# An attention and recurrence pipeline with its step reordered on every engine

## The edit

Every engine's step gets another order, and the recurrent scan, its decays, the hidden rows and the logits form a stage "scan" of their own, one step after "rec" and in the same step as "route", so the number of steps stays 38. q and k are projected, turned and split first in a step; k is stored right after q, and the nine loads stand together behind both stores. The gates' projections and the sum of gates move to the middle of a step. Most new functions (`query`, `forget`, `hidden` and so on) hold the old lines, unchanged.

```diff
--- before.py
+++ after.py
@@ -53,7 +53,7 @@
 PARTS = 4
 
 
-STAGES = {"y": 0, "qk": 1, "max": 2, "att": 3, "out": 4, "rec": 5, "route": 6}
+STAGES = {"y": 0, "qk": 1, "max": 2, "att": 3, "out": 4, "rec": 5, "scan": 6, "route": 6}
 DEPTH = max(STAGES.values())
 STEPS = NB + DEPTH
 LOOP_FROM, LOOP_TO = DEPTH + 2, NB
@@ -63,10 +63,11 @@
 V_STEPS = 37
 
 
-JOBS = [("f", "rec"), ("i", "rec"), ("q", "qk"), ("pv3", "out"), ("tr0", "out"), ("tr1", "out"),
-        ("k", "qk"), ("pv0", "att"), ("h", "rec"), ("v", "max"), ("aro", "out"), ("pv1", "att"),
-        ("pv2", "att"), ("rank", "route"), ("wo", "out"), ("x1", "rec"), (None, None), ("hid", "rec"),
-        ("lg", "rec"), ("mt", "max")]
+JOBS = [("q", "qk"), ("k", "qk"), ("pv3", "out"), ("tr0", "out"), ("tr1", "out"), ("f", "rec"),
+        ("pv0", "att"), ("i", "rec"), ("hid", "scan"), ("lg", "scan"), ("pv1", "att"), ("v", "max"),
+        ("aro", "out"), ("pv2", "att"), ("h", "rec"), ("rank", "route"), ("wo", "out"), ("x1", "rec"),
+        (None, None), ("mt", "max")]
+
...
@@ -430,6 +441,12 @@
                     sp.wait_ge(v_q.sem, v_q.of(b))
                     sp.dma_start(q_parts.rearrange("x p t -> p x t"),
                                  q_split[:].rearrange("p c (a t) -> p (c a) t", a=2)).then_inc(q_stored.sems[b.par], 16)
+                    sp.wait_ge(v_k.sem, v_k.of(b))
+                    sp.dma_start(k_parts.rearrange("x p t -> p x t"),
+                                 k_split[:].rearrange("p c (a t) -> p (c a) t", a=2)).then_inc(k_stored.sems[b.par], 16)
+
+            def load_rows(b):
+                if b.there:
 
                     if b.has(2):
                         sp.wait_ge(pe_st.sem, pe_st.of(b.back(2)))
@@ -442,24 +459,14 @@
                         sp.dma_start(
                             q_rows[row:row + n, b.par].rearrange("p h t -> p (h t)"), qv[0:n, :]).then_inc(rows_loaded.sems[b.par], 16)
                         row += n
-                if a.there:
-
-                    if a.has(1):
...
-                                 k_split[:].rearrange("p c (a t) -> p (c a) t", a=2)).then_inc(k_stored.sems[b.par], 16)
                     sp.wait_ge(k_stored.sems[b.par], k_stored.of(b))
                     kv = k_parts.rearrange("x (i h) t -> (x i) (h t)", h=NH)
                     for n, part in enumerate((0, 0, 0, 1, 1, 2)):
                         sp.dma_start(
                             k_rows[n * HD:n * HD + HD, b.par].rearrange("p h t -> p (h t)"),
                             kv[part * HD:part * HD + HD, :]).then_inc(rows_loaded.sems[b.par], 16)
+
+            def load_max(m):
                 if m.there:
 
                     if m.has(2):
...
+            def step(s):
+                a, b, m, c, d = (s.batch(n) for n in ("y", "qk", "max", "out", "rec"))
+                load_x(a)
+                load_residual(c)
+                store_parts(b)
+                load_rows(b)
+                load_max(m)
+                store_x1(d)
 
             def step_and_weights(s):
...
+            def step(s):
+                b, m, c, d, e = (s.batch(n) for n in ("qk", "max", "out", "rec", "route"))
+                rope_q(b)
+                rope_k(b)
+                rope_outputs(c)
+                normal_gates(d)
+                rope_values(m)
+                if s.i is None and s.offset == NB - 1 + STAGES["rec"]:
+
...
             pool.wait_ge(gate_in, GATE_CONSTS)
...
+            def step(s):
+                b, a, c, d, z, e = (s.batch(n) for n in ("qk", "att", "out", "rec", "scan", "route"))
+                retention(z)
+                query(b)
+                key(b)
+                exp(a, 0)
+                outputs(c, 3)
+                exp(a, 1)
+                decays(z)
+                exp(a, 2)
+                forget(d)
+                admit(d)
+                exp(a, 3)
+                outputs(a, 0)
+                hidden_rows(z)
+                exp(a, 4)
+                exp(a, 5)
+                outputs(a, 1)
+                exp(a, 6)
+                exp(a, 7)
+                turned_outputs(c)
+                second_share(e)
+                outputs(a, 2)
+                residual_rows(d)
...
+            def step(s):
+                y_, b, m, c, d, z, e = (s.batch(n) for n in ("y", "qk", "max", "out", "rec", "scan", "route"))
+                row_max(m, 0)
+                cumulate(z)
+                row_max(m, 1)
+                row_max(m, 2)
+                normalise(c)
+                row_max(m, 3)
+                if b.there:
+                    split(b, q_rope, q_split, g_q, q_stored, v_q)
+                row_max(m, 4)
+                hidden(z)
+                row_max(m, 5)
+                if b.there:
+                    split(b, k_rope, k_split, g_k, k_stored, v_k)
+                row_max(m, 6)
+                take_logits(z)
+                row_max(m, 7)
+                top_two(e)
+                row_max(m, 8)
+                gate_sum(d)
+                row_max(m, 9)
+                gate_sum_more(d)
+                take_values(m)
+                row_max(m, 10)
+                scaled_inputs(y_)
+                row_max(m, 11)
+                take_ranks(e)
+                row_max(m, 12)
+                new_info(d)
+                row_max(m, 13)
+                residual(c)
+                row_max(m, 14)
+                row_max(m, 15)
+                split_maxima(m)
+                max_rows(m)
+                places(e)
+
             all_steps(v, step, [(steps, V_STEPS * UNROLL)])
...
@@ -1271,7 +1382,7 @@
                     last.then_inc(pe["mt"].sem, 1)
 
             def logits(s):
-                d = s.batch("rec")
+                d = s.batch("scan")
                 if d.there:
                     for free, value in bank_free(s, "lg"):
                         pe_.wait_ge(free, value)
@@ -1282,60 +1393,60 @@
                     last.then_inc(pe["lg"].sem, 1)
 
             def step(s):
-                b, c, d = (s.batch(n) for n in ("qk", "out", "rec"))
+                b, c, d, z = (s.batch(n) for n in ("qk", "out", "rec", "scan"))
                 x1_of, y_of = (lambda z: x1[:, z.par]), (lambda z: y[:, z.par])
+                if b.there:
+                    pe_.wait_ge(v_y.sem, v_y.of(b))
+                project(s, "q", "qk", wq, y_of)
+                max_scores(s, 0)
+                project(s, "k", "qk", wk, y_of)
+                max_scores(s, 1)
+                scores(s, 0)
+                max_scores(s, 2)
+                scores(s, 1)
+                outputs(s, 3, "out")
+                max_scores(s, 3)
+                turn_outputs(s)
+                scores(s, 2)
+                max_scores(s, 4)
                 if d.there:
                     pe_.wait_ge(v_x1.sem, v_x1.of(d))
                 project(s, "f", "rec", wf, x1_of)
-                max_scores(s, 0)
-                project(s, "i", "rec", wi, x1_of)
-                max_scores(s, 1)
-                if b.there:
-                    pe_.wait_ge(v_y.sem, v_y.of(b))
-                project(s, "q", "qk", wq, y_of)
-                scores(s, 0)
-                max_scores(s, 2)
-                max_scores(s, 3)
-                outputs(s, 3, "out")
-                scores(s, 1)
-                turn_outputs(s)
-                scores(s, 2)
-                max_scores(s, 4)
                 max_scores(s, 5)
-                project(s, "k", "qk", wk, y_of)
                 scores(s, 3)
                 outputs(s, 0, "att")
                 max_scores(s, 6)
-                project(s, "h", "rec", wh, x1_of)
+                project(s, "i", "rec", wi, x1_of)
                 scores(s, 4)
                 max_scores(s, 7)
+                if z.there:
+
+                    pe_.wait_ge(v_hid.sem, v_hid.of(z))
+                turn(s, "hid", "scan", lambda z: hid)
+                logits(s)
+                scores(s, 5)
+                outputs(s, 1, "att")
+                max_scores(s, 8)
                 values(s)
-                max_scores(s, 8)
                 max_scores(s, 9)
-                scores(s, 5)
+                scores(s, 6)
+                scores(s, 7)
+                max_scores(s, 10)
                 if c.there:
                     pe_.wait_ge(g_o.sem, g_o.of(c))
                 turn(s, "aro", "out", lambda z: o_rope)
-                scores(s, 6)
-                max_scores(s, 10)
-                outputs(s, 1, "att")
-                scores(s, 7)
                 outputs(s, 2, "att")
                 max_scores(s, 11)
+                project(s, "h", "rec", wh, x1_of)
+                max_scores(s, 12)
                 ranks(s)
-                max_scores(s, 12)
                 if c.there:
                     pe_.wait_ge(a_at.sem, a_at.of(c))
                 project(s, "wo", "out", wo, lambda z: o_T)
                 max_scores(s, 13)
+                max_scores(s, 14)
+                max_scores(s, 15)
                 turn(s, "x1", "rec", x1_of)
```

(111 more changed lines are left out.)

## The program it belongs to

```python
a_in = x + inverse_haar(gate * haar(x))        # gate from cond_1024: a scale per batch and feature
q, k, v = rope(a_in @ Wq.T + bq), rope(a_in @ Wk.T + bk), rope(a_in @ Wv.T + bv)   # 16 heads of 16
probs = softmax(q @ k.T / sqrt(16))
x1 = x + (rope(probs @ v, -rope) @ Wo.T + bo)  # 32 batches of 256 tokens, 256 features
f, i = sigmoid(x1 @ W_f.T + b_f), sigmoid(x1 @ W_i.T + b_i)
f, i = f / (f + i + 1e-8), i / (f + i + 1e-8)
lc = cumsum(log(f + 1e-8))
hidden = cumsum(exp(lc[-1] - shifted(lc)) * i * (x1 @ W_h.T + b_h)) + exp(lc) * cond_1024
w, e = top_2(softmax(hidden @ gate_w))         # 8 experts, weights made to sum to 1
out = x1 + sum(w * expert_ffn(hidden, e))      # silu(h @ Wg) * (h @ Wu) @ Wd
```

## Where the time went without the edit

| | |
|---|---|
| time, median of 3 | 2385.01 us (2381.1 to 2385.56) |
| profiled execution, span | 2377.8 us |
| busy: PE, DVE, ACT, POOL | 78%, 65%, 36%, 42% of the span |
| chain that ended last | PE 45%, DVE 20%, DMA 15% |
| of it, DMA of k | k_parts<-stage_mem 7%, scores_mem<-k_parts 7% |
| busy from 800 to 1000 us: PE, DVE, ACT, POOL | 154.03, 164.17, 94.71, 105.76 us of 200 |

### Its profile

The page is one execution under the profiler, slowest core; times in us unless marked ns, Lnnn a source line. Parts: engine busy times, 40 slices in busy tenths (PEclk is TensorE's granted clock), DMA queues, the critical chain, the costliest instruction groups (busy, mean ns, idle before and its releaser), DMA issues.

```text
span 2377.8 us, 39115 instructions
## 1 busy us (share of the span) xinstructions
PE 1859.0 (78%) x10528; PEld 1362.3 (57%) x10529; DVE 1551.9 (65%) x3315; ACT 863.2 (36%) x1320; POOL 987.0 (42%) x849
## 2 busy tenths in 40 slices
PE   3487777777777777777777777608999999999998
PEld 2254545554555555455555544406777777777776
DVE  3578788788878878887887887583433343343343
ACT  1154444454444445444444545532122112112211
POOL 2363554455355445535544553252222222222222
PEclk9698888897888888788888879759999999999999
DMA  4435434423433342343334233411233223223222
GB/s 127 94 81 111 109 70 83 99 63 70 98 84 70 86 94 65 69 94 88 69 82 98 65 70 71 174 52 33 48 50 50 48 48 50 48 48 50 48 48 43
DMA packets 138383, 175.14 MB, mean 74 GB/s; under 512 B 15024, under 2 KB 125872, under 8 KB 130224
## 3 DMA queue, kind: packets, MB, share of 16 engines
q1 hardware_dynamic: 112560, 138.53, 25.8%
q0 software_dynamic: 25728, 35.67, 8.6%
HBM read 103.02 MB, written 70.59 MB: 73 GB/s over the span
## 4 chain that ended last, share of the span: by engine, by line
PE 45%; DVE 20%; DMA 15%; issue 7%; SPq 4%; ACT 3%; DVEq 0%; POOLq 0%; ACTq 0%; POOL 0%
PE ps_job L1390 10%; PE ps_st L1359 8%; PE ps_st L1373 7%; DMA k_parts<-stage_mem 7%; DMA scores_mem<-k_parts 7%; PE ps_job L1159 6%; DVE stage_mem L805 4%; PE ps_st L1204 3%; PE ps_job L1186 3%; DVE mx L836 2%; PE ps_sm L1220 2%; SPq L460 2%; PE ps_sm L1368 2%; DVE r_b L862 2%; DVE stage_mem L847 2%
## 5 line engine op out<-in xcount | busy, mean ns | idle before, releaser
L836 DVE TENSOR_REDUCE mx<-ps_sm 128x2 f32<-128x512 f32 x512 | 337.6, 679 | 239.1 <-PE ps_sm L1220 190.0
L1220 PE MATMUL ps_sm<-scores_mem 96*128 96x256 bf16 x1024 | 211.1, 303 | 304.2 <-DVE mx L836 201.2
L633 POOL DMA_INDIRECT out_rows<-ysb,xb x136 | 212.0, 1559 | 566.2 <-DVE ysb L1125 534.5
L673 ACT ACTIVATE att_mem<-ps_st 128x1024 f32<-128x1024 f32 x256 | 259.5, 1030 | 213.7 <-PE ps_st L1204 143.2
L609 POOL DMA_INDIRECT sorted_rows<-hrow,slots x128 | 126.3, 987 | 493.7 <-issue 300.1
L1103 DVE CAST xb_T<-ps_sm 128x256 fp32r<-128x256 f32 x136 | 57.7, 425 | 412.0 <-PE ps_sm L1382 412.0
L1220 PEld LDWEIGHTS ps_sm<-scores_mem 96*128 96x128 bf16 x1024 | 91.2, 105 | 399.2 <-DVE mx L836 229.2
L791 ACT COPY gu_T<-ps_sm 128x512 f32<-128x512 f32 x136 | 79.9, 587 | 607.1 <-PE ps_sm L1368 607.1
L1390 PE MATMUL ps_job<-wd_all,gu_T 128*128 x1088 | 265.7, 387 | 21.9 <-issue 20.6
L1159 PE MATMUL ps_job<-mid_mem 128*128 128x256 f32 x768 | 255.9, 493 | 5.5 <-DVE att_mem L805 2.0
L1390 PEld LDWEIGHTS ps_job<-wd_all,gu_T 128*128 128x128 f32 x1088 | 195.7, 190 | 60.8 <-issue 38.4
(11 more groups left out here) (161 smaller groups left out, 3599.2 us busy)
## 6 DMA issues: line engine op xcount, KB each, us to landing
scores_mem<-k_parts SPq DMA_DIRECT2D x192, 128.0 KB, 4.5
xb<-sorted_rows SPq DMA_DIRECT2D x136, 136.0 KB, 2.1
q_parts<-stage_mem SPq DMA_DIRECT2D x32, 384.0 KB, 2.7
scores_mem<-q_parts SPq DMA_DIRECT2D x32, 384.0 KB, 4.5
k_parts<-stage_mem SPq DMA_DIRECT2D x32, 384.0 KB, 6.0
stage_mem<-in_xT SPq DMA_DIRECT2D x32, 256.0 KB, 5.5
scores_mem<-q_parts SPq DMA_DIRECT2D x32, 256.0 KB, 5.3
mid_mem<-in_xT SPq DMA_DIRECT2D x32, 256.0 KB, 5.3
```

The costliest lines, as they stand in the source:

```text
L633: pool.indirect_dma_start(out=out, out_offset=bass.IndirectOffsetOnAxis(ap=xb[:, n.par, ROW_ID:ROW_ID + 1].bitcast(U32), axis=0), in_=ysb[ ...
L673: act.activation(probs[:, at:at + 2], ps_st[u % 2][:], ACT.Exp, scale=SCALE).then_inc(a_exp.sem, 1)
L836: v.tensor_reduce(mx[:, :, h], ps_sm[h % 2][:], AX.X, ALU.max).then_inc(v_max.sem, 1)
L1220: last = pe_.matmul(ps_sm[h % 2][:, c], q_rows[0:SPLIT_ROWS, b.par, h, c * P:c * P + P], k_rows[0:SPLIT_ROWS, b.par, h], start=True, stop= ...
```

## On the chip

Run time went up by 4.5%.

The changed kernel took 2490.04 us (2484.48 to 2495.46) against 2383.06 us before: ratio 1.0451, interval 1.0422 to 1.048. It is 107 us slower.

What follows compares the result with a forecast made beforehand. The prediction took a loop through memory (split, store and loads of k, next first scores) to bound the attention steps, with no engine as the bound. Its sum was 2385 - 130 + 10 = 2265 us, range 2200 to 2330 us.

Steps and rivals of the forecast that it cites:

- The second hand-over: Output projection needs VectorE's new_info before writing its bank; VectorE was forecast to wait about 1.99 us, plus 0.4 for scores.
- a loop through memory: Attention steps: k's split, store (6.34 us) and loads, then next first scores, close the 47.66 us step; the change removes it.
- VectorE's 39.1 us of work: Attention step: VectorE, busy 164.17 of 200 us, has 39.1 us of work, which becomes the step's floor.
- 4.4 us of VectorE's waits: Attention step: about 4.4 us of VectorE idle expected on top of its 39.1 us of work.
- The named ones: VectorE's forecast waits: 1.99 us for the output projection, 0.4 for scores, about 2 for maxima's rows and alternating buffers.
- a step would take 43.5 us: Attention steps: 43.5 us instead of 47.66, saving 4.2 us in some 31 steps, 130 us in all.
- its slower case: New waits between engines lengthen the step to 49 us, with 10 us at the end: about 2437 us; slower had chance 0.06.
- the last step would take 10 us more: Last step, which held routing alone, also gets the last scan and logits: 10 us added back, an estimate.
- The way to the other side: Kernel ends slower if new waits between engines exceed the 8.6 us by which a step exceeds VectorE's work; chance 0.06.

## Review

### Why the prediction was wrong

The forecast was 2265 us, in a range of 2200 to 2330 us, with a chance of 0.06 for slower; the time was 2490.04 us, 4.5% over the kernel before.

**Main cause.** The new order closed a step by two hand-overs between engines. In the old order they cost next to nothing: from 400 to 1300 us VectorE had no wait for GpSimd there, and TensorE 1.1 us in all for `new_info`. First, GpSimd's scatter of the routed batch, last in its step in both orders, now stands in the way of q, which is projected first in a step: q was ready at 785.22 us and was turned only from 790.06 us on. Second, the output projection's bank comes free only with VectorE's `new_info` (the projection h times the input gate), late in the step. With the scatter moved one step later alone, a step fell from 48.03 to 45.82 us (2430.46 us in all); with `new_info` taken two row maxima earlier alone, to 46.22 us (2432.06 us). With both, and the last outputs of attention earlier as well, it fell to 44.00 us and the kernel took 2354.35 us, 0.9832 of the kernel before, with the rest of the change in place. The last outputs alone did nothing (48.02 us a step). The second hand-over was in the forecast, the first was not.

**That a loop through memory (split of k, store, loads, the next step's first scores) closed the step before: right, but it was worth less.** After the change TensorE waits for no load of k from 400 to 1300 us. With k alone moved right behind q (projection, turning, split and store), and nothing of the gates, the scan and the logits changed, the kernel took 2336.41 us, 0.9755 of the kernel before, and a step 43.96 us against 45.13. So this part of the change is good for about 2.5%, and the rest of it (q first in a step, another order of gates, scan and logits) cost that and more. With the hand-overs gone, the 44.00 us of a step are no less than with k's move alone: the rest of the new order gained nothing in the step that these times could show.

**That VectorE's 39.1 us of work would then be the floor: right in size.** It was busy 37.1 us of a step in the changed kernel, from 400 to 1300 us. Before, it was 38.1 us there: the 39.1 came from the busy share of 200 us times one long step.

**That 4.4 us of VectorE's waits would stand on top: this step failed.** The changed kernel has 11.1 us of them a step. The named ones came to 4.3 us, but not in their parts, so that this agreement is luck: VectorE waits 56.1 / 18.1 = 3.1 us behind the output projection, where 2.4 were expected, and 1.2 us for the other scores and the maxima's rows, where 2 were expected. Not named were 6.7 us: for the turned outputs of attention, 47.0 / 18.1 = 2.6 us; for the ranks of the routing, 1.5 us; for q from GpSimd, 1.5 us; for the logits, 1.1 us. Of these, the one for GpSimd is on the loop that sets the step, since the step fell by 2.21 us with the scatter moved away. The forecast went through VectorE's order and TensorE's and put nothing down for GpSimd, which was busy 105.76 of 200 us before. The place of the turning of q behind four scatters (785.21 to 790.03 us) wasn't in it.

**That a step would take 43.5 us, from 47.66: wrong in two ways.** It took 48.03 us on average. Even with the three edits together it stayed at 44.00 us, and VectorE still waited 5.2 us a step. And the 47.66 us came from one pair of steps; over 31 steps the kernel before takes 45.13 us, so the gain to be had was 47.66 - 45.13 = 2.5 us a step less than the sum said. For the same reason its slower case, 49 us a step, gave only 2437 us, where 48.03 us a step took 2490.04.

**That the last step would take 10 us more: right in kind.** The stretch from the last maxima to the first expert matmul grew by 14.1 us, of the 104.8 us by which the traced execution was longer. It grew by 11 to 15 us in every kernel with the scan one step later, and by 1.2 us in the one that moves k alone.

**The way to the other side** that was named, new waits over 8.6 us, is what happened; it was given too small a chance, since the waits were counted along VectorE and TensorE and not along all engines.

**Left open.** How much of the scatter's 2.21 us is the start of the split and how much is which of VectorE's operations run beside GpSimd's, and TensorE's clock behind its wait (both below), wasn't separated. VectorE's total work a step was no smaller with the scatter later (723.31 / 19.2 = 37.6 us against 37.1). What the last outputs are worth once the scatter is gone wasn't either.

### What to carry to other kernels

When a change takes a long transfer off the path, the next bound can be the loop over all the engines' orders and not the fullest engine: walk it once through every engine, also the half idle ones, and ask what each stands behind. An operation that ends one step late (a scatter, a table) must not stand ahead of the operation that starts the next step. A wait counts only if none behind it on the same engine would end at the same time: with the 47.0 us of waits for the turned outputs cut to 20.1 alone, the wait for GpSimd grew from 26.5 to 48.7 us and the step stayed as it was.

### What the runs showed of the hardware

TensorE's wait cost more than the wait. After 4.79 us without work the projection of the input gate took 3.62 us at a granted clock of 0.50, that is 1.2 GHz; with the scatter later the wait was 1.64 us, and the same eight matmuls took 1.89 us at 1.00, 2.4 GHz. This holds beyond the one step: from 400 to 1300 us that projection took 3.19 to 3.62 us each of 19 times in the changed kernel, and 1.89 us in 15 of 19 with the scatter later. So a part of what the scatter's place cost may be the clock's; no run separates it. The windows over just these projections, first in the changed kernel, then with the scatter later:

```profile
799.68:803.70 4.02, 4.02 (x11) 3.00 (x12) 3.83 (x4) 0.00 (x0) 3.94 (x3) 0.50 0.34 98
```

```profile
806.73:808.62 1.89, 1.89 (x12) 1.57 (x11) 1.70 (x4) 0.00 (x0) 1.41 (x2) 1.00 0.90 271
```

The Trainium skill, "TensorE: Matmul & The Clock Gate", What's actually happening, gives these two clocks; the trace agrees.

VectorE's operations stretch beside GpSimd's. The scan of two tiles in SBUF took 1660 ns in the changed kernel, beside GpSimd's products of 1.71 and 1.64 us, and 680 ns beside the scatter's issues (min, median, max in ns; first the changed kernel, then the scatter later):

```profile
L1030 DVE TENSOR_TENSOR_SCAN mid_mem<-ones_row,mid_mem x38: 1632/1660/1686, 401.2 to 1297.1; 128x256 f32<-128x256 f32 x38
```

```profile
L1031 DVE TENSOR_TENSOR_SCAN mid_mem<-ones_row,mid_mem x38: 664/680/693, 435.5 to 1279.2; 128x256 f32<-128x256 f32 x38
...
L910 DVE CAST stage_mem<-stage_mem x38: 415/1862/3356, 430.6 to 1281.4; 128x512 bf16<-128x512 f32 x38
```

In return the first cast of a split, 408 to 428 ns in the changed kernel, took up to 3356 ns with the scatter later: the one at 809.91 us ran beside the last scatter's issue and two of GpSimd's products behind it. "SBUF — State Buffer" of the Trainium skill, Who interferes with whom, says that an instruction of VectorE with two inputs in SBUF contends with one of GpSimd that reads SBUF. The scan's 1660 against 680 ns agrees.
